# Node updates of a graph network in groups of five blocks, with the node's own part and the resets moved into the projection

## The chip, the cores and the metric

The kernel runs on one core of a Trainium2 chip. A core has a matrix engine (TensorE, "PE" in the profile, its weight loads "PEld"), a vector engine (VectorE, "DVE"), a scalar engine (ScalarE, "ACT"), a general engine (GpSimd, "POOL") and a queue engine (SyncE, "SP"). The metric is the device time of one execution in microseconds.

## The reference

Four graph networks run one after the other on 3125 nodes and 103125 edges, sorted by target, with 64 features a node. Each is followed by a residual and a layer norm. The change touches only the third, which has three layers; for layer `l`:

```
m    = relu(concat([x[src], edge_attr]) @ msg_W[l] + msg_b[l])
aggr = segment_sum(m, dst) * inv_cnt
h    = concat([aggr, x]) @ agg_W[l] + agg_b[l]
x    = l2norm(relu(h))              # h / max(sqrt(sum(h*h)), 1e-12)
if l < 2:
    edge_attr = relu(concat([x[src], x[dst], edge_attr]) @ edge_W[l] + edge_b[l])
```

The product with `agg_W[l]` is a sum of two: `aggr` by its first 64 rows and the node's own `x` by its last 64 rows.

## The kernel before

Nodes lie in `S.NB` = 25 blocks of 128, block `b` of `G.x` being 128 partitions by 64 features. Edges are taken in 202 tiles of 512. The kernel is a row of phases. Each phase is a block of code for each engine, and a barrier of all engines, with the clearing of the phase's semaphores, stands between two phases. So within a phase engines run against each other through semaphores, and nothing of one phase overlaps the next.

A layer of the third network (tags A, B, C for `l` = 0, 1, 2) has four phases:

1. `project_phase`. For each block, TensorE turns `G.x` (L385) to get the block with its features in the partitions, ScalarE copies that to `xT` (L411), TensorE multiplies by the layer's weights `wcat` (L391), and VectorE copies the product from PSUM into `table` (L437). `wcat` has 64 columns for layer A and 192 for B and C. SyncE stores the table to DRAM in groups of seven blocks (L368), for the gathers of the edges. Beside it, ScalarE and VectorE split each value of a block into three bf16 numbers, `node_parts`: ScalarE casts (L402), VectorE takes the rest (L428), ScalarE casts the rest (L406), VectorE takes the last one (L432). Their order in each engine is written out: ScalarE does the copy of block `b`, then the first cast of `b-3` and the second of `b-5`; VectorE does the table copy of `b`, then the rest of `b-4` and the last part of `b-6`. Four buffers (`U`) go round.
2. `first_window_phase`. VectorE alone: it copies two small vectors (`window`, `base_cur`) and sets `G.acc` (69 partitions by 3200) to zero (L327, L328, L330).
3. `edge_phase`. The messages of all edges, summed by target into `G.acc`, with the sums of block `b` in columns `b*128` to `b*128+127` (features in the partitions).
4. `node_update_phase`. For each block TensorE turns `G.x` (L1755), multiplies the sums by `w_sum` (L1747) and the turned block by `w_self` (L1749); ScalarE copies the turned block (L1766); VectorE scales by `inv_cnt` and adds the bias (L1774), then adds the own part (L1776). Two buffers go round. After all 25 blocks VectorE does the relu, the square, the sum of each row, the floor and the reciprocal and the last product on all blocks at once (L1779 to L1787), with a square root on ScalarE (L1768) between. Layer C adds `x0` (L1789). `link(...)` makes VectorE wait for its own last instruction.

The updated `G.x` goes into the next layer's projection, or, after layer C, in the norm phase. The matrices for all layers are loaded in `setup_phase` by DMAs that ScalarE's queue issues.

Of the kernel before, what the change touches and what calls it, by code (L numbers as in the profile page):

```python
# [6 lines left out]
ALU = mybir.AluOpType  # L7
ACT = mybir.ActivationFunctionType
# [332 lines left out]
def project_phase(nc, S, G, tag, wcat, wcols, outs, parts=None, spread=None):  # L341
# [3 lines left out]
    with ExitStack() as ctx:  # L345
# [10 lines left out]
        spread_clear, spread_in = sem("spread_clear" + tag), sem("spread_in" + tag)  # L356
        groups = [(b, min(b + GROUP, S.NB)) for b in range(0, S.NB, GROUP)]
        with nc.Block() as block:
# [14 lines left out]
            @block.gpsimd  # L373
            def _(pool):
                if spread:
                    pool.memset(spread[0], 0.0).then_inc(spread_clear, 1)

# [21 lines left out]
            def _(act):  # L399
                def first(b):  # L400
                    act.wait_ge(tb, b + 1)
                    act.copy(parts[:, b, 0:D], origin(b)).then_inc(p1_ok, 1)  # L402
# [13 lines left out]
                if parts is not None:  # L416
                    for b in range(S.NB - 3, S.NB + 2):
                        if b < S.NB:
                            first(b)
                        second(b - 2)  # L420

            @block.vector
            def _(dve):
                def remainder(b):
# [3 lines left out]
                    dve.tensor_tensor(rest[b % U][:, :], origin(b), parts[:, b, 0:D], ALU.subtract).then_inc(r1_ok, 1)  # L428
# [4 lines left out]
                for u in range(U):  # L433
                    dve.memset(xT[u][D:D + 1, :], 1.0).then_inc(ones, 1)
                for b in range(S.NB):
# [1293 lines left out]
def node_update_phase(nc, S, G, tag, w_sum, w_self, bias, out):  # L1729

    with ExitStack() as ctx:
        sb = lambda name, shape, dt: ctx.enter_context(nc.sbuf_tensor(name + tag, shape, dt))
        sem = phase_semaphores(nc, ctx, tag)
        xT = [sb(f"u_xT{u}", [D, P], F32) for u in (0, 1)]
        hid, square = sb("u_hid", [P, S.NB, D], F32), sb("u_square", [P, S.NB, D], F32)
        norm = sb("u_norm", [P, S.NB], F32)
        ps_t = [ctx.enter_context(nc.psum_tensor(f"ps_ut{tag}{u}", [P, 512], F32)) for u in (0, 1)]
        ps_m = [ctx.enter_context(nc.psum_tensor(f"ps_um{tag}{u}", [P, 512], F32)) for u in (0, 1)]
        turned, copied, product, scaled, taken, chain, sq_ok, root_ok = (
            sem("u_" + n) for n in ("turned", "copied", "product", "scaled", "taken", "chain", "sq", "root"))  # L1740
        with nc.Block() as block:
            @block.tensor
            def _(pe):
                def multiply(b):
                    if b >= 2:
                        pe.wait_ge(taken, b - 1)
                    pe.matmul(ps_m[b % 2][:, 0:D], G.acc[0:D, b * P:(b + 1) * P], w_sum, start=True, stop=True)  # L1747
                    pe.wait_ge(copied, b + 1)
                    pe.matmul(ps_m[b % 2][:, D:2 * D], xT[b % 2][:, :], w_self, start=True, stop=True).then_inc(product, 1)  # L1749

                for b in range(S.NB):

                    if b >= 2:
                        pe.wait_ge(copied, b - 1)
                    pe.transpose(ps_t[b % 2][0:D, 0:P], G.x[:, b, :], G.ident[:, :]).then_inc(turned, 1)  # L1755
                    if b >= 1:
                        multiply(b - 1)
                multiply(S.NB - 1)

            @block.scalar  # L1760
            def _(act):
                for b in range(S.NB):
                    act.wait_ge(turned, b + 1)
                    if b >= 2:
                        act.wait_ge(product, b - 1)
                    act.copy(xT[b % 2][:, :], ps_t[b % 2][0:D, 0:P]).then_inc(copied, 1)  # L1766
                act.wait_ge(sq_ok, 1)
                act.activation(norm[:, :], norm[:, :], ACT.Sqrt).then_inc(root_ok, 1)  # L1768

            @block.vector  # L1770
            def _(dve):
                for b in range(S.NB):
                    dve.wait_ge(product, b + 1)
                    dve.scalar_tensor_tensor(hid[:, b, :], ps_m[b % 2][:, 0:D], G.inv_cnt[:, b:b + 1], bias, ALU.mult, ALU.add).then_inc(scaled, 1)  # L1774
                    dve.wait_ge(scaled, b + 1)
                    dve.tensor_tensor(hid[:, b, :], hid[:, b, :], ps_m[b % 2][:, D:2 * D], ALU.add).then_inc(taken, 1)  # L1776
                dve.wait_ge(taken, S.NB)
                link = Chain(dve, chain)
                link(dve.tensor_scalar(hid[:, :, :], hid[:, :, :], 0.0, None, ALU.max))  # L1779
                link(dve.tensor_tensor(square[:, :, :], hid[:, :, :], hid[:, :, :], ALU.mult))  # L1780
                link(dve.reduce_sum(norm[:, :], square[:, :, :], axis=AX.X))

                link(dve.tensor_scalar(norm[:, :], norm[:, :], 1e-24, None, ALU.max))
                dve.sem_inc(sq_ok, 1)
                dve.wait_ge(root_ok, 1)
                link(dve.reciprocal(norm[:, :], norm[:, :]))
                link(dve.tensor_tensor(G.x[:, :, :], hid[:, :, :], norm[:, :].unsqueeze(2).broadcast_to([P, S.NB, D]), ALU.mult))  # L1787
                if out:
                    link(dve.tensor_tensor(G.y[:, :, :], G.x[:, :, :], G.x0[:, :, :], ALU.add))  # L1789
# [17 lines left out]
def gnn_program(nc, x, src, dst, edge_attr_16, edge_attr_64, W_node, W_edge, attn_src, attn_dst, ln_gamma, ln_beta,  # L1807
# [13 lines left out]
    with ExitStack() as ctx:  # L1821
# [14 lines left out]
                  "table_w0": D, "table_w1": 3 * D, "table_w2": 3 * D, "msg0": P, "msg1": P, "msg2": P, "edge0": P, "edge1": P,  # L1836
# [139 lines left out]
```

## Time and profile before

| | |
|---|---|
| median of 3 runs | 4562.31 us (4559.87 to 4562.45) |
| the profiled execution | 4549.42 us, its span 4547.6 us |
| mean granted TensorE clock | 0.916 of full speed |
| PE, PEld busy | 3718.7 us (82%), 3266.1 us (72%) |
| DVE busy | 3371.4 us (74%) |
| ACT busy | 1731.6 us (38%) |
| POOL busy | 2808.4 us (62%) |

The busy shares are means over the whole span. The phases of the change are short stretches with their own bounds, so they are read from the trace by time. Three kinds of rows are used below. A row of busy time by stretch has the stretch's start and end and its length, then for PE, PEld, DVE, ACT and POOL the busy us (and the instructions), then the granted clock (0.50 is 1.2 GHz, 1.00 is 2.4 GHz), the DMA share and GB/s. A row of the timeline has its start and its length in us, the engine (SPq is SyncE's queue), line, operation, output and inputs with their shapes, how many in a row, and in brackets how long the engine had been idle and what ended that. A row of a group has the count, then either the shortest, median and longest ns with first and last start, or busy us, mean ns and idle us before.

The span is counted from the first to the last instruction; the execution's time is 1.8 us more.

### The profile page before, as it was taken

How to read it: one execution, taken by the hardware profiler on the slowest of the kernel's cores; microseconds unless marked ns; L12 is line 12 of the kernel's file. 1: busy time of each engine (PE TensorE's matmuls, PEld its weight loads, DVE VectorE, ACT ScalarE, POOL GpSimd, SP SyncE). 2: the span in 40 equal slices, each digit the busy share in tenths (PEclk: the TensorE clock that was granted, in tenths of full speed). 3: DMA queues.
4: the chain of work that ended last, by engine and by line, in shares of the span. 5: the costliest groups of instructions: out<-in, count | busy, mean ns of one | idle time of the engine just before them, and what ended most of it. 6: DMA issues, size and time to landing. Idle time of an engine off the chain costs nothing. (4 is left out here: it accounts for less than half of the span.)

```text
span 4547.6 us, 118014 instructions
## 1 busy us (share of the span) xinstructions
PE 3718.7 (82%) x33436; PEld 3266.1 (72%) x33436; DVE 3371.4 (74%) x10023; ACT 1731.6 (38%) x5964; POOL 2808.4 (62%) x2947
## 2 busy tenths in 40 slices
PE   2888888888595777777768889898879888888877
PEld 1677767777594666666657888888858888888777
DVE  5788888888756777767737778777657777777565
ACT  0555555555213444444322333333323333333220
POOL 0777777777003777777717777777717777777500
PEclk9999999999697999999959999999959999999879
DMA  1111111111002333333324444444322322222100
GB/s 29 37 35 35 35 35 35 35 35 30 8 2 58 98 99 100 99 95 99 101 54 128 125 124 133 123 129 127 114 73 86 88 85 85 86 85 86 51 1 9
DMA packets 397961, 328.77 MB, mean 72 GB/s; under 512 B 189467, under 2 KB 347474, under 8 KB 397796
## 3 DMA queue, kind: packets, MB, share of 16 engines
q1 hardware_dynamic: 301322, 182.28, 13.9%
q0 software_dynamic: 93440, 143.92, 12.7%
q8 instruction: 79, 1.29, 0.1%
q10 hardware_dynamic: 3034, 0.56, 0.1%
q14 instruction: 86, 0.70, 0.0%
HBM read 251.73 MB, written 74.75 MB: 72 GB/s over the span
## 5 line engine op out<-in xcount | busy, mean ns | idle before, releaser
L575 POOL DMA_INDIRECT s_rows<-table,s_index x808 | 773.5, 957 | 246.9 <-issue 217.0
L1076 PE MATMUL ps_p<-parts,adj 128*128 128x192 bf16 (+1 forms) x3750 | 334.2, 249 | 67.1 <-DVE parts L1154 64.4
L1076 PEld LDWEIGHTS ps_p<-parts,adj 128*128 128x128 fp8e4 x3750 | 321.1, 118 | 80.1 <-issue 41.0
L696 ACT ACTIVATE s_away<-iota_p,src_neg 128x128 f16<-128x128 f16 x808 | 255.3, 386 | 0.0
L758 PE MATMUL ps_counts<-s_ohkey,s_ohsrc 128*128 128x500 f16 x808 | 214.2, 389 | 40.6 <-issue 40.1
L604 DVE TENSOR_SCALAR s_ohkey<-iota_key,s_key 128x500 f16<-128x500 f16 x808 | 243.3, 362 | 0.0
L740 PE MATMUL ps_turned<-iota_key,iota_p 128*128 128x256 f16 x1212 | 178.3, 287 | 37.4 <-PEq L134 37.4
L625 DVE TENSOR_TENSOR adj<-adj,ps_counts 128x500 f32 x202 | 134.0, 664 | 53.0 <-issue 52.1
L740 PEld LDWEIGHTS ps_turned<-iota_key,iota_p 128*128 128x128 f16 x1212 | 124.6, 103 | 54.5 <-issue 37.6
L716 ACT ACTIVATE s_mdiag<-stack_id,s_mcol 80x20 f32<-80x20 f32 x202 | 62.6, 310 | 212.6 <-DVE s_mcol L631 211.1
L1399 POOL DMA_INDIRECT e_rows0B<-src_table,e_index0B x104 | 99.8, 960 | 70.5 <-ACT e_index3B L1522 39.1
L1399 POOL DMA_INDIRECT e_rows0C<-table_c,e_index0C x104 | 98.9, 951 | 71.0 <-ACT e_index3C L1522 39.6
L758 PEld LDWEIGHTS ps_counts<-s_ohkey,s_ohsrc 128*128 128x128 f16 x808 | 72.5, 107 | 93.4 <-issue 50.5
L1389 POOL MEMSET e_ea_lastA<- 128x256 f32 x1 | 0.3, 311 | 220.5 <-POOLq L134 220.5
L631 DVE TENSOR_REDUCE s_mcol<-ps_masked 80x1 f32<-80x512 f32 x202 | 136.0, 673 | 0.6 <-PE ps_masked L776 0.4
L1399 POOL DMA_INDIRECT e_rows0A<-src_table,e_index0A x116 | 109.5, 944 | 42.6 <-issue 32.5
L799 PEld LDWEIGHTS ps_sums<-s_oh,s_msg 128*69 128x69 f32 x1616 | 134.2, 150 | 1.3 <-DVE acc L671 0.6
L701 ACT ACTIVATE s_ohsrc<-s_away 128x512 f16<-128x512 f16 x202 | 127.2, 630 | 16.9
L1399 POOL DMA_INDIRECT e_rows3A<-src_table,e_index3A x116 | 110.0, 949 | 37.6 <-issue 31.4
L799 PE MATMUL ps_sums<-s_oh,s_msg 128*69 128x20 f32 x1616 | 132.6, 218 | 0.5 <-DVE acc L671 0.5
L1399 POOL DMA_INDIRECT e_rows4A<-src_table,e_index4A x116 | 109.6, 945 | 36.4 <-issue 35.8
L1399 POOL DMA_INDIRECT e_rows2A<-src_table,e_index2A x116 | 109.9, 948 | 35.3 <-issue 33.2
(1017 smaller groups left out, 13800.1 us busy)
## 6 DMA issues: line engine op xcount, KB each, us to landing
s_rows<-table,s_index POOLq DMA_INDIRECT x808
adj<-turned_counts SPq DMA_DIRECT2D x25, 400.0 KB
s_ea<-in_edge_attr_dram SPq DMA_DIRECT2D x201, 32.0 KB
e_ea0A<-in_edge_attr_dram SPq DMA_DIRECT2D x29, 128.0 KB
e_ea1A<-in_edge_attr_dram SPq DMA_DIRECT2D x29, 128.0 KB
e_ea2A<-in_edge_attr_dram SPq DMA_DIRECT2D x29, 128.0 KB
e_ea3A<-in_edge_attr_dram SPq DMA_DIRECT2D x29, 128.0 KB
e_ea4A<-in_edge_attr_dram SPq DMA_DIRECT2D x29, 128.0 KB
```

The costliest lines, as they stand in the source:

```text
L575: pool.indirect_dma_start(rows[q][:, j, :], None, table0, bass.IndirectOffsetOnAxis(ap=index[q][:, j:j + 1], axis=0)).then_inc(rows_in[q], 16)
L604: ins = dve.tensor_scalar(ohkey[q][j][:, :], G.iota_key[:, :], key[:, bass.ds(t, 1), j], None, ALU.is_equal)
L625: dve.tensor_tensor(window, window, ps_a[:, 0:S.NB * W], ALU.add).then_inc(adj_ok, 1)
L631: dve.reduce_max(mcol[q][:, :], ps_m[0:H * W, :], axis=AX.X).then_inc(mcol_ok, 1)
L696: ins = act.activation(away[q][:, j, :], G.iota_p[:, :], ACT.Abs, bias=G.src_neg[:, bass.ds(t, 1), j])
L701: act.activation(ohsrc[q][:, :, :], away[q][:, :, :], ACT.Relu, bias=1.0, scale=-1.0).then_inc(src_ok, 1)
L716: act.activation(mdiag[q][:, :], G.stack_id[0:H * W, :], ACT.Identity, scale=mcol[q][:, 0:1]).then_inc(mdiag_ok, 1)
L740: pe.matmul(out, G.iota_p[:, :], G.iota_key[:, 0:columns], start=True, stop=True)
L758: ins = pe.matmul(ps_a[:, 0:S.NB * W], ohsrc[q][:, j, :], ohkey[q][j][:, :], start=(j == 0), stop=(j == J - 1))
L799: ins = pe.matmul(ps_w[0:C0 + 1, 0:W], msg[q][:, j, :], oh[q][:, j, :], start=(j == 0), stop=(j == J - 1))
L1076: ins = pe.matmul(ps[n % NPS][:, 0:n_cols], weights[:, b, m * P:(m + 1) * P], parts[(k - 1) % 2][:, b, 0:n_cols], start=(b == 0), stop=(b ...
L1399: pool.indirect_dma_start(rows[q][:, j, :], None, table, bass.IndirectOffsetOnAxis(ap=index[q][:, j:j + 1], axis=0)).then_inc(rows_in[q], 16)
```

## The change

The node's own part `x @ agg_W[l][64:128] + agg_b[l]` becomes 64 more columns of the projection's weights. They land in `table` beside the others, aren't stored to DRAM, and at the projection's end ScalarE copies them over `G.x`, which nothing else reads until the update. The update then has one fp32 matmul for each block, five blocks to a PSUM bank, and VectorE and ScalarE work on five blocks (128x320) at a time; relu and square go to ScalarE. The two copies and the zeroing of `first_window_phase` go into the projection, the zeroing on GpSimd. The bias is loaded as one row (1x64) in place of a broadcast (128x64).

```diff
-def project_phase(nc, S, G, tag, wcat, wcols, outs, parts=None, spread=None):
+def project_phase(nc, S, G, tag, wcat, wcols, outs, parts=None, spread=None, own=None):
...
             @block.gpsimd
...
+                if own is not None:
+                    pool.memset(G.acc[:, :], 0.0).then_inc(fresh, 1)
+                    pool.wait_ge(fresh, 3)
...
             @block.scalar
...
+                if own is not None:
+                    act.wait_ge(tb, S.NB)
+                    act.wait_ge(p3_ok, S.NB)
+                    act.copy(G.x[:, :, :], table[:, :, own:own + D]).then_inc(own_ok, 1)
+                    act.wait_ge(own_ok, 1)
...
             @block.vector
...
+                if own is not None:
+                    dve.tensor_copy(G.window[:, :], G.iota_w[:, :]).then_inc(fresh, 1)
+                    dve.tensor_copy(G.base_cur[:, :], G.base_i[:, :]).then_inc(fresh, 1)
...
-def node_update_phase(nc, S, G, tag, w_sum, w_self, bias, out):
+def node_update_phase(nc, S, G, tag, w_sum, out):
...
+                for g, (b0, b1) in enumerate(groups):
+                    for b in range(b0, b1):
+                        ins = pe.matmul(ps[g][:, (b - b0) * D:(b - b0 + 1) * D], G.acc[0:D, b * P:(b + 1) * P], w_sum, start=True, stop=True)
+                    ins.then_inc(product, 1)
...
+                def combine(g):
+                    n = (groups[g][1] - groups[g][0]) * D
+                    dve.wait_ge(product, g + 1)
+                    dve.tensor_tensor(span(hid, g), ps[g][:, 0:n].rearrange("p (b c) -> p b c", c=D), wide(G.inv_cnt, g), ALU.mult).then_inc(scaled, 1)
+                    dve.wait_ge(scaled, g + 1)
+                    dve.tensor_tensor(span(hid, g), span(hid, g), span(G.x, g), ALU.add).then_inc(summed, 1)
+
+                def lengths(g):
+                    dve.wait_ge(square_ok, g + 1)
+                    dve.reduce_sum(norm[:, groups[g][0]:groups[g][1]], span(square, g), axis=AX.X).then_inc(norm_ok, 1)
...
+                link(dve.tensor_scalar(norm[:, :], norm[:, :], 1e-24, None, ALU.max))
+                dve.wait_ge(root_ok, 1)
+                link(dve.reciprocal(norm[:, :], norm[:, :]))
+                for g in range(NG):
+                    dve.tensor_tensor(span(G.x, g), span(hid, g), wide(norm, g), ALU.mult).then_inc(unit_ok, 1)
+                    if out:
+                        dve.wait_ge(unit_ok, g + 1)
+                        dve.tensor_tensor(span(G.y, g), span(G.x, g), span(G.x0, g), ALU.add).then_inc(x_ok, 1)
...
+                for g in range(NG):
+                    act.wait_ge(summed, g + 1)
+                    act.activation(span(hid, g), span(hid, g), ACT.Relu).then_inc(relu_ok, 1)
+                    act.wait_ge(relu_ok, g + 1)
+                    act.activation(span(square, g), span(hid, g), ACT.Square).then_inc(square_ok, 1)
+                act.wait_ge(chain, 1)
...
-                        project_phase(nc, S, G, "ABC"[l], wt[f"table_w{l}"][0:D + 1, 0:width], width, outs, parts, spread)
-                        first_window_phase(nc, S, G, "ABC"[l], [G.acc[:, :]])
+                        project_phase(nc, S, G, "ABC"[l], wt[f"table_w{l}"][0:D + 1, 0:width + D], width + D, outs, parts, spread, width)
```

On TensorE, the update of layer A stands before like this, the three matmuls of a block repeated (`ps_ut` is the turned block, `ps_um` the two products):

```order
L1755 MATMUL ps_utA<-ident,x 64x128 x2
L1747 MATMUL ps_umA<-weights,acc 128x64
L1749 MATMUL ps_umA<-weights,u_xT0A 128x64
L1755 MATMUL ps_utA<-ident,x 64x128
L1747 MATMUL ps_umA<-weights,acc 128x64
L1749 MATMUL ps_umA<-weights,u_xT1A 128x64
```

After the change it is one row. The rows behind it are already layer B's projection, whose product has 256 columns now:

```order
L1760 MATMUL ps_uA<-weights,acc 128x64 x25
L1755 UNCONDITIONAL_BRANCH
L381 UNCONDITIONAL_BRANCH
L388 MATMUL ps_tB<-ident,x 64x128 x3
L394 MATMUL ps_mB<-weights,xTB 128x256
```

Of 75 matmuls 25 stay, and none of them waits for ScalarE's copy or for VectorE.

On VectorE, the same phase's last block and tail stand before like this:

```order
L1774 SCALAR_TENSOR_TENSOR u_hidA<-ps_umA,inv_cnt,weights 128x64
L1776 TENSOR_TENSOR u_hidA<-u_hidA,ps_umA 128x64
L1779 TENSOR_SCALAR u_hidA<-u_hidA 128x1600
L1780 TENSOR_TENSOR u_squareA<-u_hidA 128x1600
L1781 TENSOR_REDUCE u_normA<-u_squareA 128x25
L1783 TENSOR_SCALAR u_normA<-u_normA 128x25
```

After the change the end of it (the last two of five groups, then the tail) is:

```order
L1768 TENSOR_TENSOR u_hidA<-ps_uA,inv_cnt 128x320
L1770 TENSOR_TENSOR u_hidA<-u_hidA,x 128x320
L1774 TENSOR_REDUCE u_normA<-u_squareA 128x5
L1768 TENSOR_TENSOR u_hidA<-ps_uA,inv_cnt 128x320
L1770 TENSOR_TENSOR u_hidA<-u_hidA,x 128x320
L1774 TENSOR_REDUCE u_normA<-u_squareA 128x5 x2
L1782 TENSOR_SCALAR u_normA<-u_normA 128x25
L1784 RECIPROCAL u_normA<-u_normA 128x25
L1786 TENSOR_TENSOR x<-u_hidA,u_normA 128x320 x5
```

The sum of the squares of a group now stands one group behind its product, and the relu and the square of all blocks are gone from this engine.

On ScalarE, the end of layer A's projection stands after the change like this (the casts of the last blocks, then the new copy):

```order
L405 CAST node_partsA<-tabA 128x64
L409 CAST node_partsA<-prestA 128x64
L405 CAST node_partsA<-tabA 128x64
L409 CAST node_partsA<-prestA 128x64 x3
L427 COPY x<-tabA 128x1600
```

The copy is the last instruction of the phase on its engine, behind every cast.

## Rows read from the trace of the kernel before

**Rows 1.** Busy time by engine in layer A's update and layer B's projection.
```profile
2306.70:2349.50 42.80, 34.57 (x125) 26.15 (x125) 19.58 (x56) 6.66 (x26) 0.00 (x0) 0.50 0.00 1
2350.40:2381.00 30.60, 25.43 (x75) 16.65 (x75) 16.32 (x79) 14.12 (x75) 0.31 (x1) 0.50 0.57 131
```

**Rows 2.** The same view, two stretches of 38 us inside layer B's edge phase.
```profile
2920.00:2958.00 38.00, 33.39 (x282) 30.84 (x280) 26.90 (x64) 10.39 (x39) 28.86 (x31) 0.82 0.41 120
2958.00:2996.00 38.00, 34.34 (x338) 32.23 (x339) 29.83 (x76) 13.71 (x49) 28.85 (x31) 1.00 0.44 128
```

**Rows 3.** Node update: first matmul, VectorE's 25 scalings, two last multiplications.
```profile
2306.80 0.63 PE L1755 MATMUL ps_utA<-ident,x 128*64 128x128 f32 x2 [2.39 <-PEq L134]
...
L1774 DVE SCALAR_TENSOR_TENSOR u_hidA<-ps_umA,inv_cnt,weights x25: 282/284/285, 2308.5 to 2341.4; 128x64 f32<-128x64 f32 x25
...
3333.30 0.63 PE L1747 MATMUL ps_umB<-weights,acc 64*128 64x64 f32 x2
3333.73 0.63 PE L1749 MATMUL ps_umB<-weights,u_xT0B 64*128 64x64 f32 x2
```

**Rows 4.** Timeline, tail of layer A's update, and the last addition of layer C's.
```profile
2346.72 0.18 DVE L1783 TENSOR_SCALAR u_normA<-u_normA 128x25 f32<-128x25 f32 x1
...
2347.60 1.83 DVE L1787 TENSOR_TENSOR x<-u_hidA,u_normA 128x1600 f32<-128x1600 f32 x1
...
4341.02 1.82 DVE L1789 TENSOR_TENSOR y<-x 128x1600 f32<-128x1600 f32 x1
```

**Rows 5.** Timeline, one two-block round of layer B's projection.
```profile
2357.52 0.98 PE L391 MATMUL ps_mB<-weights,xTB 65*128 65x192 f32 x2
...
2358.54 0.36 DVE L437 COPY tabB<-ps_mB 128x192 f32<-128x192 f32 x1 [0.75 <-PE ps_mB L391]
2358.81 0.22 DVE L428 TENSOR_TENSOR prestB<-x,node_partsB 128x64 f32<-128x64 f32 x1
...
2359.06 0.24 ACT L406 CAST node_partsB<-prestB 128x64 bf16<-128x64 f32 x1 [0.69 <-DVE prestB L428]
...
2359.61 0.98 PE L391 MATMUL ps_mB<-weights,xTB 65*128 65x192 f32 x2
```

**Rows 6.** VectorE's table copies by width: ns min/median/max, first to last start.
```profile
L437 DVE COPY tabA<-ps_mA x25: 223/225/225, 1392.6 to 1411.1; 128x64 f32<-128x64 f32 x25
L437 DVE COPY tabB<-ps_mB x25: 357/358/358, 2353.0 to 2377.3; 128x192 f32<-128x192 f32 x25
```

**Rows 7.** Timeline, layer A: projection's end, first window, start of the edge phase.
```profile
1412.50 0.61 DVE L432 TENSOR_TENSOR node_partsA<-prestA,node_partsA 128x64 bf16<-128x64 f32 x3
1414.28 0.18 DVE L327 COPY window<-iota_w 128x20 f32<-128x20 f32 x1 [1.16 <-PEq L134]
...
1418.90 0.19 ACT L1507 COPY e_src_nowA<-src_f 128x4 f32<-128x4 f32 x1 [6.04 <-PEq L134]
```

**Rows 8.** Timeline, layer B: last store's issue, first window, start of the edge phase.
```profile
2380.19 0.54 SPq L368 DMA_DIRECT2D dst_table<-tabB  x1
2384.16 0.18 DVE L327 COPY window<-iota_w 128x20 f32<-128x20 f32 x1 [4.71 <-PEq L134]
...
2388.78 0.19 ACT L1507 COPY e_src_nowB<-src_f 128x4 f32<-128x4 f32 x1 [9.59 <-PEq L134]
```

**Rows 9.** Single instructions of other widths on ACT, DVE and POOL.
```profile
L701 ACT ACTIVATE s_ohsrc<-s_away 128x512 f16<-128x512 f16 x202 | 127.2, 630 | 16.9
...
1426.29 0.42 DVE L1484 TENSOR_TENSOR e_msg0A<-ps_mA,e_rows0A 128x256 f32<-128x256 f32 x1 [0.18 <-DMA e_rows0A<-src_table,e_index0A]
...
L376 POOL MEMSET y<- 128x256 f32 x2 | 0.6, 312 | 104.3 <-POOLq L134 104.3
...
L566 POOL MEMSET s_ea_last<- 128x64 f32 x1 | 0.2, 151 | 103.7 <-POOLq L134 103.7
```

**Rows 10.** Timeline, start of layer B's projection on POOL and DVE.
```profile
2350.48 0.31 POOL L376 MEMSET y<- 128x256 f32 x1 [50.05 <-POOLq L134]
2350.57 0.59 DVE L434 MEMSET xTB<- 1x128 f32 x4 [1.15 <-PEq L134]
```

More of the change, by code:

```diff
@@ L355, in project_phase @@
         origin = (lambda b: G.x[:, b, :]) if spread else (lambda b: table[:, b, :])
-        spread_clear, spread_in = sem("spread_clear" + tag), sem("spread_in" + tag)
+        spread_clear, spread_in, fresh, own_ok = (sem(n + tag) for n in ("spread_clear", "spread_in", "fresh", "own"))
         groups = [(b, min(b + GROUP, S.NB)) for b in range(0, S.NB, GROUP)]
@@ L401, in first @@
                     act.wait_ge(tb, b + 1)
-                    act.copy(parts[:, b, 0:D], origin(b)).then_inc(p1_ok, 1)
+                    act.copy(parts[:, b, 0:D], origin(b)[:, 0:D]).then_inc(p1_ok, 1)
                 def second(b):
@@ L427, in remainder @@
                     dve.wait_ge(p1_ok, b + 1)
-                    dve.tensor_tensor(rest[b % U][:, :], origin(b), parts[:, b, 0:D], ALU.subtract).then_inc(r1_ok, 1)
+                    dve.tensor_tensor(rest[b % U][:, :], origin(b)[:, 0:D], parts[:, b, 0:D], ALU.subtract).then_inc(r1_ok, 1)
                 def third(b):
@@ L1726, in _ @@
                          ([(1, pick_mixed), (0, sources_mixed), (0, turn_picked)] if mixed else []), TURNS, stop=stop)
-def node_update_phase(nc, S, G, tag, w_sum, w_self, bias, out):
+def node_update_phase(nc, S, G, tag, w_sum, out):
+    PER = 5
     with ExitStack() as ctx:
@@ L1733, in node_update_phase @@
         sem = phase_semaphores(nc, ctx, tag)
-        xT = [sb(f"u_xT{u}", [D, P], F32) for u in (0, 1)]
         hid, square = sb("u_hid", [P, S.NB, D], F32), sb("u_square", [P, S.NB, D], F32)
         norm = sb("u_norm", [P, S.NB], F32)
[L1737 to L1740, printed above, removed]
+        groups = [(b, min(b + PER, S.NB)) for b in range(0, S.NB, PER)]
+        NG = len(groups)
+        ps = [ctx.enter_context(nc.psum_tensor(f"ps_u{tag}{g}", [P, 512], F32)) for g in range(NG)]
+        product, scaled, summed, relu_ok, square_ok, norm_ok, chain, root_ok, unit_ok, x_ok = (
+            sem("u_" + n) for n in ("product", "scaled", "summed", "relu", "square", "norm", "chain", "root", "unit", "x"))
+        span = lambda a, g: a[:, groups[g][0]:groups[g][1], :]
+        wide = lambda a, g: a[:, groups[g][0]:groups[g][1]].unsqueeze(2).broadcast_to([P, groups[g][1] - groups[g][0], D])
         with nc.Block() as block:
@@ L1743, in _ @@
             def _(pe):
[L1744 to L1757, printed above, removed]
@@ L1760, in _ @@
             @block.scalar
             def _(act):
[L1762 to L1767, printed above, removed]
-                act.activation(norm[:, :], norm[:, :], ACT.Sqrt).then_inc(root_ok, 1)
[L1770 to L1789, printed above, removed]
@@ L1856, in gnn_program @@
                     copies.append((wt[f"edge{l}"][k * D:(k + 1) * D, k * D:(k + 1) * D], edge_W[l, 2 * D:3 * D, :]))
-            copies += [(wt[f"sum{l}"][0:D, :], agg_W[l, 0:D, :]), (wt[f"self{l}"][0:D, :], agg_W[l, D:2 * D, :]),
-                       (wt[f"bias{l}"], everywhere(agg_b[l, :]))]
+            own = 3 * D if l else D
+            copies += [(wt[f"sum{l}"][0:D, :], agg_W[l, 0:D, :]), (wt[f"table_w{l}"][0:D, own:own + D], agg_W[l, D:2 * D, :]),
+                       (wt[f"table_w{l}"][D:D + 1, own:own + D], flat(agg_b[l, :]))]
             c = 0 if l == 0 else D
@@ L1939, in gnn_program @@
                         nc.all_engine_barrier()
-                    node_update_phase(nc, S, G, "ABC"[l], wt[f"sum{l}"][0:D, :], wt[f"self{l}"][0:D, :], wt[f"bias{l}"], l == 2)
+                    node_update_phase(nc, S, G, "ABC"[l], wt[f"sum{l}"][0:D, :], l == 2)
             norm_phase(nc, S, G, "2", False, G.x)
```

17 lines of the change are left out of this document (14 added, 3 removed).

## The prediction

> **What bounds the kernel now.** I read the busy time by stretch first. The edge phases are most of a layer and the change leaves them alone. In two neighbouring stretches of 38 us the clock is 0.82 and 1.00 and TensorE gets 282 and 338 matmuls done, but GpSimd is busy 28.86 and 28.85 us on 31 and 30 gathers [rows 2]. The gathers pace that phase, so a little more or less of anything else changes nothing there. The stretches at the layers' seams are another matter, since each phase ends in a barrier and whatever ends last in it is paid in full. In layer A's update TensorE is busy 34.57 of 42.80 us, at a clock of 0.50 throughout, with VectorE at 19.58 and ScalarE at 6.66 [rows 1]. There a matmul taken away is time taken away. The projection of layer B is a chain over three engines (TensorE 25.43, VectorE 16.32, ScalarE 14.12 of 30.60 us, clock 0.50 again) [rows 1], and `first_window_phase` is a phase of one engine. So the sum is made seam by seam.
>
> **The update.** Before: the first matmul starts at 2306.80 and VectorE's 25 scalings run from 2308.5 to 2341.4 [rows 3], 1.37 us a block, which is TensorE's three products. The last product over all blocks starts at 2347.60 and takes 1.83 [rows 4]. From first matmul to end that is 42.6 us.
>
> After: 25 products of 128 weights by 64 columns without a wait. Two such products stand 0.43 us apart where no transpose lies between them (3333.30, 3333.73), and each pair of passes takes 0.63 [rows 3]. The last one starts 24 x 0.43 = 10.3 us after the first and VectorE can take group 5 at 11.0. VectorE on 320 columns: 256 columns take 0.42 [rows 9] and 1600 take 1.83 [rows 4], so 1.05 ns a column and 0.49 us. ScalarE on 320: 64 columns take 0.24 [rows 5] and 512 take 0.63 [rows 9], so 0.46. A group costs VectorE three instructions, about 1.5 us, and ScalarE 0.9, both less than the 2.15 in which TensorE makes a group. Groups 1 to 4 are therefore hidden and the last is exposed: 0.49 + 0.49 + 0.46 + 0.46 + 0.49, with five hand-overs of some 0.04, is 2.6, to 13.6. From the floor to the start of the last product it was 0.88 (2346.72 to 2347.60) [rows 4], to 14.5. The last product in five pieces is between 1.83 (as one) and 5 x 0.52 = 2.6; I take 2.1, since instructions of one engine that don't wait for each other overlap a little. That ends at 16.6, so 26.0 less, for A and B each. Layer C had one more addition of 1.82 that began 0.03 after the product (4341.02) [rows 4], 44.5 in all. After, five products and five additions alternate, each addition waiting for its product: 4.7 (bounds 3.7 and 5.2), ending at 19.2, so 25.3 less. Together **77.3 us less**. ScalarE's relu and square are added work, but behind TensorE except for the last group. If that cover went (0.43 falling below 0.3), VectorE's 1.5 a group would be next.
>
> **The first window.** From its first copy to the first instruction of the edge phase it is 1414.28 to 1418.90 in layer A [rows 7] and 2384.16 to 2388.78 in B [rows 8], 4.62 both times: the work, one barrier and one clearing of semaphores. The projection keeps the barrier that stood ahead of it. Taking C as B, **13.9 us less**. The zeroing now runs on GpSimd: 256 columns take 0.312 and 64 take 0.151 [rows 9], so 3200 take 2.8 us, under a phase of 22 us or more in which GpSimd has nothing else but 0.31 of `y` [rows 10]. The two small copies stand on VectorE ahead of its first table copy, which waits for TensorE anyway. Uncovered they would be 0.4 a layer.
>
> **The wider projection.** The table copies of A (64 columns) start 18.5 us apart from first to last, those of B (192) 24.3 [rows 6]. That is 0.77 and 1.01 a block, so 0.12 a block for 64 columns, 3.0 us a layer. But B's pace comes from a round over two blocks: product 2357.52, table copy 2358.54, rest 2358.81, cast 2359.06, next product 2359.61, 2.09 us [rows 5]. In this round stand one product's 0.98, all of it columns at most (0.33 for 64 more), and one table copy (0.358 for 192 against 0.225 for 64 [rows 6], so 0.07 for 64 more). That bounds it at 0.20 a block, 4.9 us. I take 3.7 for B and for C, between the two, since the product's latency is part columns and part fixed. For A the same 3.0 is the upper bound and the table copy alone (0.07 a round, 0.8 us) the lower; I take 2.1, since two 64-column products already stand 0.43 apart [rows 3], so part of the columns hides behind the loading of 128 weights.
>
> At the end ScalarE copies 1600 columns: 0.24 + 1536 x 0.87 ns = 1.6 us, behind the last cast and the last part. In A the last part ends at 1413.11 and the next phase's first instruction comes 1.17 later [rows 7]. No store is waited for there, so the copy lies on the path: 1.6 more. In B the phase is held by its stores: the last is issued at 2380.19 and the next phase starts at 2384.16 [rows 8], so it had landed at about 2383.0. The parts end as far behind the last table copy as in A (2377.3 + 2.0 = 2379.3), and the copy at 2380.9. Hidden, with 2 us to spare. The same in C. Together **11.1 us more** (2.1 + 1.6 + 3.7 + 3.7).
>
> The bias row in the setup is shorter, with as many DMAs; I put it at nothing, as no later phase reads it for long.
>
> **Sum.** 77.3 + 13.9 - 11.1 = 80.1 us less. The profiled execution took 4549.4, so 4469 for one like it; the median of the runs is 12.9 above the profiled one, and I take the difference from the median: 4562.3 - 80.1 = **4482 us**. 0.2% (9 us) is about what a measurement can tell from no change here.
>
> **Rule against row.** The granted clock is 0.50 through 34.57 us of nearly gapless fp32 matmuls [rows 1], so I price the 25 that stay at 1.2 GHz. The Trainium skill (TensorE: Matmul & The Clock Gate, Part 1: The HAM clock gate) says that sustained matmul activity releases the throttle. By it the shortened stream could reach 2.4 GHz. The trace disagrees for this stream; what it would give is the second case below.
>
> **The cases.**
> 1. As summed, 4482, with 4474 to 4490 from its bounds (projection 3.0 to 4.9 a layer in B and C and 0.8 to 3.0 in A, tails of the update, some us from run to run). Chance 0.66.
> 2. TensorE is granted 1.00 in the update, because no transposes and hand-overs break the stream. Then 0.43 becomes 0.22, VectorE's 1.5 a group paces it, and each update loses another 3.3: 4472. If the projection rose too, its round would lose up to half of 0.98, some 6 us a layer: 4466 at the least. Against it stands the clock in [rows 1]. Chance 0.08.
> 3. GpSimd's zeroing holds up VectorE. VectorE's memset of `xT` starts 0.09 after GpSimd's of `y` and takes 0.59 [rows 10]; the zeroing would run from 2350.8 to 2353.6, and if the two small copies had to wait for its end, VectorE would come to the first table copy (2353.0 [rows 6]) 0.9 late. Three times that is 3 us, partly taken up by the ring of four buffers: 4485. The Trainium skill (SBUF — State Buffer, section "SBUF: two separate sides") has the reason: VectorE's two-port copies and GpSimd share one pair of ports by an exclusive lock. No row of before shows the two long enough together. Chance 0.13.
> 4. The first window's gain is given back. Something ran unseen in its 4.62 us (engines reaching the next phase's code, stores landing), and the edge phase begins that much later: 13.9 lost, 4496. For it: B's stores land only 1.2 us before the window starts. Against it: A has no such landing, and the same 4.62. Chance 0.08.
> 5. The other side: the edge phases lose the clock. They start after an idle TensorE at 0.50 now, and with the seam shorter they might stay there. At half clock TensorE's 338 matmuls of a 38 us stretch [rows 2] would need up to 68, so 30 lost in 38. Beyond some 100 us of half clock over the three layers together the 80 are gone; at twice that the time is 4640. Against it: at 0.82 nothing was lost, and the clock is already 0.50 ahead of those phases [rows 1]. Chance 0.03. That the gain is just eaten up to within 0.2% I give 0.02.
>
> **Range.** 4466 to 4500 holds cases 1 to 4. Faster 0.95, same 0.02, slower 0.03.
>
> **What would show it.** Right: in the update 25 products 0.43 apart, the phase some 16.6 us from first matmul to last product; table copies of B and C about 1.16 us apart in the mean; the edge phase starting about 1.2 us after ScalarE's copy in A and after the last store's landing in B; edge phases as long as before. Wrong: a clock above 0.50 at the seams, a VectorE copy of `window` or a GpSimd zeroing far longer than 0.2 and 2.8 us, ScalarE's 1600 columns well over 1.6, or an edge phase whose GpSimd pace changes.

## The result: 4478.81 us, and where it came from

| | us | runs |
|---|---|---|
| before, same chip | 4562.38 (4559.87 to 4567.49) | 4 |
| changed | 4478.81 (4476.62 to 4486.37) | 4 |
| ratio | 0.9818, 95% interval 0.9801 to 0.9835 | |
| forecast | 4482 (4466 to 4500) | |

It became 1.8% faster, 83.6 us between the medians. The profiled executions give the ledger below. A seam's first part runs from the projection's first VectorE instruction (the memset of `xT`) to the edge phase's first on ScalarE (the copy into `e_src_now`), its second from the update's first matmul to the first VectorE instruction of the next phase.

| us | before | changed | difference | forecast |
|---|---|---|---|---|
| A: projection to edge phase | 28.42 | 27.79 | -0.63 | -0.9 |
| A: update | 43.77 | 17.56 | -26.21 | -26.0 |
| B: projection to edge phase | 38.21 | 36.22 | -1.99 | -0.9 |
| B: update | 43.66 | 17.55 | -26.11 | -26.0 |
| C: projection to edge phase | 38.76 | 37.86 | -0.90 | -0.9 |
| C: update | 45.46 | 20.20 | -25.26 | -25.3 |
| sum of the seams | 238.28 | 157.18 | **-81.1** | **-80.1** |
| edge phases A, B, C | 2715.08 | 2716.62 | +1.5 | 0 |
| ahead of layer A, and behind the update of C | 1594.24 | 1601.10 | +6.9 | 0 |
| span | 4547.6 | 4474.9 | -72.7 | |

The last two rows above the span are code that the change leaves alone. How far they move of themselves shows in the twelve profiled executions of this case (two here, ten below): layer A starts between 1388.7 and 1396.4 us, in the one shown here the latest, and the edge phase of B takes 910.0 to 917.2. So the seams are compared to 0.1 us and the rest only by medians of several runs. The changed kernel run once more (the last experiment) gave 4476.58 against 4557.44 us, 80.9 less.

Busy time by stretch of the changed kernel, as in [rows 1] and [rows 2]: layer A's update, layer B's projection, and 38 us inside B's edge phase.

```profile
2311.00:2328.00 17.00, 10.92 (x50) 10.74 (x50) 9.57 (x22) 4.92 (x11) 0.00 (x0) 0.50 0.00 0
2328.50:2363.30 34.80, 29.82 (x75) 17.00 (x75) 20.29 (x81) 15.84 (x76) 3.01 (x2) 0.50 0.53 122
2938.00:2976.00 38.00, 32.98 (x322) 30.60 (x321) 30.44 (x74) 12.62 (x46) 28.85 (x31) 1.00 0.45 127
```

TensorE's records in the update fall from 125 to 50 and its busy time from 34.57 to 10.92 us, at the same clock of 0.50. The projection has one more ScalarE instruction and VectorE busy 4 us more. In the edge phase GpSimd is busy 28.85 of 38 us on 31 instructions, just as before.

The groups of the update (shortest, median and longest ns, first and last start), then its tail in the timeline, which answer to [rows 3] and [rows 4]:

```profile
L1760 PE MATMUL ps_uA<-weights,acc x50: 417/417/464, 2311.1 to 2321.6; 64*128 64x64 f32 x50
L1768 DVE TENSOR_TENSOR u_hidA<-ps_uA,inv_cnt x5: 490/490/490, 2313.5 to 2322.0; 128x320 f32<-128x320 f32 x5
```

```profile
2322.01 0.49 DVE L1768 TENSOR_TENSOR u_hidA<-ps_uA,inv_cnt 128x320 f32<-128x320 f32 x1 [0.72 <-PE ps_uA L1760]
2322.54 0.49 DVE L1770 TENSOR_TENSOR u_hidA<-u_hidA,x 128x320 f32<-128x320 f32 x1
...
2323.06 0.47 ACT L1798 ACTIVATE u_hidA<-u_hidA 128x320 f32<-128x320 f32 x1 [1.16 <-DVE u_hidA L1770]
2323.57 0.47 ACT L1800 ACTIVATE u_squareA<-u_hidA 128x320 f32<-128x320 f32 x1
2324.07 0.49 DVE L1774 TENSOR_REDUCE u_normA<-u_squareA 128x5 f32<-128x320 f32 x1 [0.64 <-ACT u_squareA L1800]
2324.59 0.18 DVE L1782 TENSOR_SCALAR u_normA<-u_normA 128x25 f32<-128x25 f32 x1
...
2325.48 2.10 DVE L1786 TENSOR_TENSOR x<-u_hidA,u_normA 128x320 f32<-128x320 f32 x5
```

Each of the five groups waits for TensorE (0.72 in the bracket). The last one then goes from engine to engine uncovered, and the last product ends at 2327.58, 16.5 us after the first matmul. The forecast said 16.6.

The table copies (before: [rows 6]), then the two ends that answer to [rows 7] and [rows 8]:

```profile
L448 DVE COPY tabA<-ps_mA x25: 267/291/292, 1399.1 to 1419.5; 128x128 f32<-128x128 f32 x25
L448 DVE COPY tabB<-ps_mB x25: 398/425/425, 2331.6 to 2359.2; 128x256 f32<-128x256 f32 x25
```

```profile
1420.93 0.61 DVE L440 TENSOR_TENSOR node_partsA<-prestA,node_partsA 128x64 bf16<-128x64 f32 x3
1421.63 1.52 ACT L427 COPY x<-tabA 128x1600 f32<-128x1600 f32 x1 [0.35 <-DVE node_partsA L440]
...
1424.16 0.19 ACT L1518 COPY e_src_nowA<-src_f 128x4 f32<-128x4 f32 x1 [1.00 <-PEq L134]
```

```profile
2361.25 0.55 SPq L368 DMA_DIRECT2D dst_table<-tabB  x1
2361.49 1.52 ACT L427 COPY x<-tabB 128x1600 f32<-128x1600 f32 x1 [0.35 <-DVE node_partsB L440]
...
2364.84 0.19 ACT L1518 COPY e_src_nowB<-src_f 128x4 f32<-128x4 f32 x1 [1.83 <-PEq L134]
```

In A the edge phase begins 1.0 us after the copy's end: the copy lies on the path. In B it begins 1.83 after, held by the stores: the copy had some 0.8 us to spare there, where the forecast had 2.

The start of B's projection (before: [rows 10]) has a surprise:

```profile
2328.53 0.31 POOL L376 MEMSET y<- 128x256 f32 x1 [23.88 <-POOLq L134]
2328.62 0.59 DVE L442 MEMSET xTB<- 1x128 f32 x4 [1.04 <-PEq L134]
2328.78 2.76 POOL L378 MEMSET acc<- 69x3200 f32 x1
...
2329.24 2.33 DVE L444 COPY window<-iota_w 128x20 f32<-128x20 f32 x1
...
2329.32 2.35 DVE L445 COPY base_cur<-base_i 1x202 int32<-1x202 int32 x1
...
2331.60 0.40 DVE L448 COPY tabB<-ps_mB 128x256 f32<-128x256 f32 x1
```

A copy of 128x20 that took 0.18 us [rows 7, 8] takes 2.33 beside GpSimd's zeroing, and both copies end with the zeroing, at 2331.54 to 2331.67. The first table copy comes 3.0 us after the phase's start, where it was 2.5. Whether that costs anything is for an experiment.

### The profile page after: what moved, and what is told of

Same layout as the page of the kernel before. It is cut to its first block and busy times, and to the rows that moved or that the text cites. A ratio compares the mean times of both kernels' runs of the same rounds, so it can differ in the third digit from the quotient of the medians.

```text
span 4474.9 us, 117290 instructions
## 1 busy us (share of the span) xinstructions
PE 3659.0 (82%) x33211; PEld 3218.9 (72%) x33211; DVE 3346.2 (75%) x9922; ACT 1730.9 (39%) x5922; POOL 2824.9 (63%) x2950
## 5 line engine op out<-in xcount | busy, mean ns | idle before, releaser
L1410 POOL DMA_INDIRECT e_rows5A<-src_table,e_index5A x116 | 109.8, 946 | 35.4 <-issue 33.8
```

What stands on the lines that cost most here:

```text
L1410: pool.indirect_dma_start(rows[q][:, j, :], None, table, bass.IndirectOffsetOnAxis(ap=index[q][:, j:j + 1], axis=0)).then_inc(rows_in[q], 16)
```

## The experiments

My theory: the update is TensorE's string of fp32 matmuls, so what counts is that 50 of 75 are gone; the window phase's 4.6 us are a second, separate gain; the wider projection is the price. Rivals: the gain is the grouping (fewer, wider instructions on VectorE); VectorE paces the update now; the window phase's gain is given back; the slow copies cost time.

**1. The window phase put back**, and its three resets taken out of the projection (all else as changed).

```diff
-                if own is not None:
-                    pool.memset(G.acc[:, :], 0.0).then_inc(fresh, 1)
-                    pool.wait_ge(fresh, 3)
...
+                        first_window_phase(nc, S, G, "ABC"[l], [G.acc[:, :]])
```

> The changed kernel with first_window_phase put back behind each projection and its three resets taken out of it. My theory (a phase of its own costs its work, one barrier and one clearing, 4.62 us a layer in the trace of before, and inside the projection the resets are almost free): the three seams get 4.6 longer each, less 0.3 to 0.5 for VectorE's first table copy, which no longer comes late behind the small copies; some 4491 against the changed kernel's 4479, and the projections' first table copy 0.3 to 0.5 us earlier after the phase's start. Rival (the first window's gain is given back in the edge phase): within 3 us of the changed kernel, with the edge phases shorter by what the window phase takes.

Measured: 4496.42 us, ratio to the kernel before 0.9875 (0.9859 to 0.9892). From the projection's start to the edge phase it took 32.16, 40.84 and 42.14 us, so 4.37, 4.62 and 4.28 more than the changed kernel: 13.3 together, and the update is the same (17.56). The time stands 5 us above my 4491; the edge phases of this execution, 884.85, 917.17 and 923.85 us, are 9.3 longer together than the changed kernel's, not shorter as the rival wants. Layer B's timeline:

```profile
2360.55 0.18 DVE L327 COPY window<-iota_w 128x20 f32<-128x20 f32 x1 [3.43 <-PEq L134]
2360.64 0.25 DVE L328 COPY base_cur<-base_i 1x202 int32<-1x202 int32 x1
2361.50 2.73 DVE L330 MEMSET acc<- 69x3200 f32 x1 [0.61 <-issue]
2365.17 0.19 ACT L1512 COPY e_src_nowB<-src_f 128x4 f32<-128x4 f32 x1 [6.43 <-PEq L134]
```

The zeroing is 2.73 of the 4.62; the rest is its lead and one barrier. The gain is given back only in small part, 0.25 us in A and 0.3 in C. In A most of that is the last table copy: 22.93 us after the phase's start here, 23.13 in the changed kernel. In C the cause is not shown. From `window` to the edge phase, layer C took longer than B already in the kernel before:

```profile
3377.18 0.18 DVE L327 COPY window<-iota_w 128x20 f32<-128x20 f32 x1 [4.85 <-PEq L134]
...
3382.21 0.19 ACT L1507 COPY e_src_nowC<-src_f 128x4 f32<-128x4 f32 x1 [10.14 <-PEq L1928]
```

That is 5.03 us, 0.4 more than in B. L1928 is one more barrier of all engines, ahead of layer C's edge phase alone; the change leaves it in place.

**2. The own part back in the update, in groups of five.** The transposes, ScalarE's copies and the second product return, by groups; the projection has its old width and no copy; the window phase stays out.

```diff
...
+                        if b + 1 < S.NB:
+                            turn(b + 1)
                         cols = slice((b - b0) * D, (b - b0 + 1) * D)
                         pe.matmul(ps[g % 2][:, cols], G.acc[0:D, b * P:(b + 1) * P], w_sum, start=True, stop=True)
+                        pe.wait_ge(copied, b + 1)
+                        ins = pe.matmul(ps_o[g % 2][:, cols], xT[b % 2][:, :], w_own, start=True, stop=True)
+                        ins.then_inc(multiplied, 1)
+                    pe.wait_ge(multiplied, b1)
+                    pe.sem_inc(product, 1)
...
```

> The changed kernel with the own part back in the update (a transpose and a second product for each block, grouped by five as the rest), the projection as wide as before and without the copy at its end; resets stay in the projection. My theory (TensorE paces the update, three products a block at 1.37 us): the update is 38 to 41 us from first matmul to end, only 2 to 4 less than before, though VectorE and ScalarE work on five blocks at a time; projections 3.3 to 3.8 us shorter than in the changed kernel; in all some 4535 to 4545. Rival (the gain of the update came from fewer and wider instructions on VectorE): update near 20 us, in all below 4500.

Measured: 4550.65 us, ratio 0.9997 (0.9987 to 1.0007). The update took 44.93 us, longer than before's 43.77, so my 38 to 41 missed, and with it 4535 to 4545 for the whole. TensorE in layer A:

```profile
2310.35 0.69 PE L1769 MATMUL ps_uA<-weights,acc 64*128 64x64 f32 x2
...
2311.80 0.69 PE L1769 MATMUL ps_uA<-weights,acc 64*128 64x64 f32 x2
...
2316.76 0.69 PE L1771 MATMUL ps_uoA<-weights,u_xT1A 65*128 65x64 f32 x2
2317.57 0.49 DVE L1781 TENSOR_TENSOR u_hidA<-ps_uA,inv_cnt 128x320 f32<-128x320 f32 x1 [6.55 <-PEq L1774]
...
2317.75 0.39 PE L1760 MATMUL ps_utA<-ident,x 128*64 128x128 f32 x1 [0.30 <-PE ps_uoA L1771]
```

A block takes 1.45 us against 1.37 before, and TensorE comes half a microsecond late at each group's end (2317.75, where 1.45 a block from 2315.79 would give 2317.24), where the wait on `multiplied` stands that I added: 25 x 0.08 and 5 x 0.5 are 4.5 us, more than grouping saves in the tail. So this kernel doesn't price grouping by itself. What it does show is that a grouped update with its 75 matmuls takes no less than an ungrouped one, and 27.4 us more than the changed one. In return the three projections are 3.67, 2.69 and 3.36 us shorter than the changed kernel's, 9.7 together.

**3. Every product of the update issued twice.**

```diff
+                        pe.matmul(ps[g][:, (b - b0) * D:(b - b0 + 1) * D], G.acc[0:D, b * P:(b + 1) * P], w_sum, start=True, stop=True)
                         ins = pe.matmul(ps[g][:, (b - b0) * D:(b - b0 + 1) * D], G.acc[0:D, b * P:(b + 1) * P], w_sum, start=True, stop=True)
```

> The changed kernel with each of the update's 25 products done twice into the same place (the same output). My theory (TensorE paces the update at 0.43 us a product): 25 more products at 0.43, each update 10.7 us longer, 32 us in all: 4511. Rival (VectorE or ScalarE pace it, about 2.1 us a group for other reasons): doubling is partly hidden and costs under 5 us a layer. Second rival (a denser stream wins the full clock): the granted clock of the stretch rises over 0.50 and the cost is half, 16 us in all.

Measured: 4508.38 us, ratio 0.9904 (0.9887 to 0.992); the updates took 28.23, 28.22 and 30.87, each 10.67 more. That is 25 x 0.427: nothing hides a product, and VectorE doesn't pace the update. The stretch of the doubled string:

```profile
2305.20:2326.80 21.60, 21.58 (x100) 21.39 (x100) 5.12 (x11) 3.76 (x8) 0.00 (x0) 0.50 0.00 1
```

TensorE is busy 21.58 of 21.60 us on fp32 products alone, and the granted clock stays at 0.50 (1.2 GHz).

**4. The changed kernel block by block**: 25 scalings, additions, relus, squares and sums of 64 columns in place of five of 320, with eight PSUM banks going round.

```diff
...
-                    dve.tensor_tensor(span(hid, g), ps[g][:, 0:n].rearrange("p (b c) -> p b c", c=D), wide(G.inv_cnt, g), ALU.mult).then_inc(scaled, 1)
...
+                    dve.tensor_tensor(hid[:, b, :], ps[b % 8][:, 0:D], G.inv_cnt[:, b:b + 1].broadcast_to([P, D]), ALU.mult).then_inc(scaled, 1)
...
```

> The changed kernel with one product a block as there, but VectorE and ScalarE taking one block at a time (128x64) in place of five (the last product and addition stay in groups). My theory: VectorE's three short instructions with their two waits take 0.6 to 0.75 us a block, more than TensorE's 0.43, so VectorE paces: 15 to 19 us in place of 10.7, less some 1.5 for a shorter last piece; each update 3 to 7 us longer, 4488 to 4500 in all. Rival (TensorE paces and the grouping is worth nothing): no longer than the changed kernel, and rather 1 us a layer shorter for the shorter tail.

Measured: 4487.67 us, ratio 0.9851 (0.9834 to 0.9867); the updates 20.77, 20.76 and 23.38, so grouping is worth 3.2 us a layer (3.21, 3.21, 3.18) of the 26. The scalings of layer A:

```profile
L1769 DVE TENSOR_TENSOR u_hidA<-ps_uA,inv_cnt x25: 213/215/226, 2316.7 to 2331.4; 128x64 f32<-128x64 f32 x25
```

The last one starts 15.4 us after the first matmul (2316.03), against 10.95 in the changed kernel: taken block by block, VectorE paces. The rival "it is the grouping" falls. The two traces divide layer A's 26.1 us: from first matmul to last scaling it was 34.6 us (2306.80 to 2341.4 [rows 3]) and is 10.95, so 23.6 are the matmuls and copies that left. From there to the end of the last product it was 8.03 (to 2349.43 [rows 4]) and is 5.57, so 2.5 are the shorter tail, since relu, square and row sums of the earlier groups are done behind TensorE.

**5. The zeroing after the small copies.** GpSimd waits until VectorE has made both.

```diff
                 if own is not None:
+                    pool.wait_ge(fresh, 2)
                     pool.memset(G.acc[:, :], 0.0).then_inc(fresh, 1)
```

> The changed kernel with GpSimd's zeroing of acc held back until VectorE's two small copies are done. In the changed kernel those copies take 2.1 to 2.35 us each, ending with the zeroing, and the first table copy of a projection comes 0.3 to 0.5 us after its product. My theory (GpSimd's zeroing holds the copies up, and the ring of four buffers takes up most of the delay): the copies take 0.18 and 0.25 us, the first table copy comes 0.3 to 0.5 us earlier after the phase's start, but the last one at most 0.3 earlier, so under 1 us in all; and the zeroing, now beside the table copies out of PSUM, slows neither. Rival (the delay is passed on in full): the last table copy also comes 0.5 us earlier. Second rival (the small copies are slow for a reason of their own, such as their operands): they stay above 2 us.

Measured: 4475.78 us (one run). The groups of the three copies and of the zeroing:

```profile
L445 DVE COPY window<-iota_w x3: 177/178/178, 1392.7 to 3297.4; 128x20 f32<-128x20 f32 x3
L446 DVE COPY base_cur<-base_i x3: 246/246/247, 1392.8 to 3297.5; 1x202 int32<-1x202 int32 x3
L379 POOL MEMSET acc<- x3: 2762/2762/2762, 1393.1 to 3297.8; 69x3200 f32 x3
```

The copies are back at 0.178 and 0.246 us, so it was the zeroing that held them. The first table copy comes 0.5, 0.3 and 0.3 us earlier. The last one comes no earlier (23.1, 30.6 and 30.6 us after the phase's start), and the edge phases begin as before the edit: 27.79, 36.23 and 37.87. The hold-up happens and costs nothing. The Trainium skill (SBUF — State Buffer, section "SBUF: two separate sides") says that a two-port VectorE operation and a GpSimd operation take the shared pair of ports by an exclusive lock, and the other blocks until the first is done; the traces agree, also for a copy of 20 columns.

**6. Groups that get smaller**, so that less is uncovered behind the last matmul.

```diff
-        groups = [(b, min(b + PER, S.NB)) for b in range(0, S.NB, PER)]
+        groups = [(0, 7), (7, 13), (13, 18), (18, 22), (22, 25)]
```

> The changed kernel with the update's five groups of 7, 6, 5, 4 and 3 blocks in place of 5 each. My theory (TensorE paces, and only the last group's five instructions are exposed): TensorE's 25 products end at the same time, the last group's instructions take 0.34 in place of 0.49, but its first must also wait for the work on the group before; 0.6 to 0.9 us less for each update, about 2 us in all. Rival (the groups before the last aren't covered, since their work is wider): no gain or a loss.

Measured: 4475.78 us (one run, by chance the same time as in experiment 5); the updates 16.95, 16.95 and 19.59, each 0.6 less, at the lower end of what I expected. The rival falls: the groups before the last stay covered.

**7. The own part's copy split** between ScalarE (10 blocks) and VectorE (15).

```diff
-                    act.copy(G.x[:, :, :], table[:, :, own:own + D]).then_inc(own_ok, 1)
+                    act.copy(G.x[:, 15:S.NB, :], table[:, 15:S.NB, own:own + D]).then_inc(own_ok, 1)
-                    act.wait_ge(own_ok, 1)
+                    act.wait_ge(own_ok, 2)
...
+                    dve.tensor_copy(G.x[:, 0:15, :], table[:, 0:15, own:own + D]).then_inc(own_ok, 1)
```

> The changed kernel with the copy of the own part over x at each projection's end split: ScalarE copies blocks 15 to 24, VectorE blocks 0 to 14. My theory (that copy of 1.52 us is on the path in layer A, where no store is waited for, and hidden behind the stores' landing in B and C): A's edge phase starts 0.7 to 0.9 us earlier after the last table copy, B's and C's within 0.2 us of the changed kernel. Rival (B and C are also held by the copy): they start 0.7 us earlier too.

Measured: 4469.09 us (one run). A's projection took 27.37, 0.42 less, so my 0.7 to 0.9 missed; B's and C's 36.21 and 37.87, no less.

```profile
1414.14 1.15 DVE L460 COPY x<-tabA 128x960 f32<-128x960 f32 x1
1414.20 0.72 ACT L427 COPY x<-tabA 128x640 f32<-128x640 f32 x1 [0.34 <-DVE node_partsA L440]
...
1416.30 0.19 ACT L1520 COPY e_src_nowA<-src_f 128x4 f32<-128x4 f32 x1 [1.38 <-PEq L134]
```

VectorE took 1.20 ns a column here, ScalarE 1.13 on its part, so the pair ends 1.15 after the start rather than 1.52: the larger part, on VectorE, took longer than I had reckoned. The copy is on the path in A alone: in B and C the stores cover it.

**8. Without the own part in the table** (it is left out: the copies take the old width, and `G.x` gets other columns; the product keeps its width).

```diff
-                    act.copy(G.x[:, :, :], table[:, :, own:own + D]).then_inc(own_ok, 1)
+                    act.copy(G.x[:, :, :], table[:, :, 0:D]).then_inc(own_ok, 1)
...
-                    dve.tensor_copy(table[:, b, :], ps_m[b % U][:, 0:wcols]).then_inc(tb, 1)
+                    dve.tensor_copy(table[:, b, 0:own or wcols], ps_m[b % U][:, 0:own or wcols]).then_inc(tb, 1)
```

> The changed kernel with the 64 more columns computed on TensorE but not copied out of PSUM by VectorE; the last copy puts table columns 0 to 63 over x, so the node's own part is left out of the update. It splits the projection's growth (first to last table copy 27.6 us against 24.3 in B and C, 20.4 against 18.5 in A). My theory (a round over two blocks in which one product and one table copy stand): the copy's share is 0.07 us in each of some 12 rounds, 0.8 us, so first to last is 26.6 to 27.0 in B and C; the rest, 2.3 to 2.7, is the product. Rival (VectorE's wider copy is the larger part): below 26.

Measured: 4465.90 us (one run). The start of B's projection, and its table copies, now as wide as before the change:

```profile
2323.26 0.59 DVE L442 MEMSET xTB<- 1x128 f32 x4 [1.04 <-PEq L134]
...
L448 DVE COPY tabB<-ps_mB x25: 332/358/358, 2326.2 to 2353.2; 128x192 f32<-128x192 f32 x25
```

From first to last it took 27.0 us, at the upper end of what I expected. But first to last is the wrong measure for a split: here and in the changed kernel the first copy comes 3.0 us after the phase's start, behind the zeroing, before the change 2.5, and by experiment 5 the last copy doesn't feel it. Counted from the phase's start, the last table copy comes at 26.8 us before [rows 6, 10], 29.9 here and 30.6 in the changed kernel. So of 3.8 us TensorE's wider product is 3.2 and VectorE's wider copy 0.7.

**9. Experiments 5, 6 and 7 together, and the changed kernel once more**, both on one chip.

> The changed kernel with three edits together: GpSimd's zeroing of the sums waits for VectorE's two small copies, the update's groups hold 7, 6, 5, 4 and 3 blocks, and the own part's copy is split (VectorE takes 15 blocks of it, ScalarE 10). By the looks at each alone, each update should be 0.61 us shorter (16.95, 16.95, 19.59), layer A's projection 0.42 shorter (27.37), the rest as in the changed kernel: 2.2 us less in the seams. If the edits share one wait, less than that. Against the changed kernel on this chip the sum is below the 9 us that a measurement tells, so the medians should not be told apart (within 0.2%), and against the kernel before the ratio should be near 0.982.

> The changed kernel once more, with more rounds. If its gain is what the stretches between the edge phases show, the ratio to the kernel before is 0.9822 (81.1 us of 4555) and at least inside 0.980 to 0.984; the stretches should measure as before to 0.05 us (27.79, 36.22, 37.86; updates 17.56, 17.55, 20.20), and what differs is in the edge phases and ahead of layer A.

Measured: all three edits 4471.20 us (4465.30 to 4471.68), ratio 0.9811 (0.9794 to 0.9827); the changed kernel 4476.58 (4468.92 to 4481.10), ratio 0.9828 (0.9812 to 0.9845). In the seams the three edits give A's projection 27.40 for 27.79 and the updates 16.95, 16.95, 19.59 for 17.57, 17.56, 20.21: 2.2 us, as the single ones add up. The medians differ by 5.4, but the runs and both intervals overlap and the profiled executions stand the other way round (spans 4468.7 and 4467.2), so the times by themselves don't tell the two apart.

## Why the prediction was right in its sum, and which step missed

- **The update, -77.3: right, -77.6.** The products stand 0.43 apart at a clock of 0.50, their spacing sets the pace (experiment 3), and the uncovered tail of the last group has the forecast's parts to 0.1 us. The last product in five pieces took the 2.10 that was taken between 1.83 and 2.6. The reason was right too: removal of matmuls, not wider instructions (experiment 4), with the reservation that experiment 2 carried a wait of its own, and 2.5 us of each 26 are the shorter tail.
- **The first window, -13.9: right in kind, -13.3.** The step that C is as B missed: in the trace of before C's stretch is 5.03 us, of which 0.4 is a barrier that stays. By experiment 1 the phase is worth 4.37 in A, 4.62 in B and 4.28 in C, so up to 0.3 of the 4.62 was given back.
- **The wider projection, +11.1: mis-sized, +9.8**, by difference (-3.5 of the projection rows, and 13.3 for the window). Its parts: the last table copy came 2.5 us later in A (2.1 forecast), of which 0.2 goes with the resets, and 3.8 in B and C (3.7). The copy of `G.x` cost 1.5 in A (1.6) and nothing in B and C, as forecast, though with some 0.8 us to spare in B rather than 2. These parts alone would make the term a little larger than 11.1. What made it smaller is the next step, so that the sum of the seams came out within 1.0 us is in part luck: errors of either sign.
- **The step that failed** is that B's and C's tails behind the last table copy would stay as they were (the forecast held B by its stores, and put down "the same in C"). B's was 6.8 us (2377.34 to 2384.16) and is 5.6 (2359.22 to 2364.84). SyncE issues its last four stores in 3.0 us before and in 2.1 after; the other 0.4 lies between the last store's issue and the next phase.

The first three of layer B's last four stores in the timeline of the kernel before, then the same three in the changed kernel:

```profile
2377.72 0.36 SPq L368 DMA_DIRECT2D src_table<-tabB  x1
2378.12 0.89 SPq L368 DMA_DIRECT2D dst_table<-tabB  x1
2379.06 1.09 SPq L368 DMA_DIRECT2D src_table<-tabB  x1
```

```profile
2359.68 0.36 SPq L368 DMA_DIRECT2D src_table<-tabB  x1
2360.08 0.54 SPq L368 DMA_DIRECT2D dst_table<-tabB  x1
2360.66 0.56 SPq L368 DMA_DIRECT2D src_table<-tabB  x1
```

With the fourth ([rows 8], and the row above for the changed kernel) the issues are 0.36, 0.89, 1.09 and 0.54 us long before, and 0.36, 0.54, 0.56 and 0.55 after. In experiment 2, with the old width and so the old pace, they are 0.36, 0.91, 0.93 and 0.54, and the tail is 6.79 again:

```profile
2374.68 0.91 SPq L368 DMA_DIRECT2D dst_table<-tabB  x1
2375.63 0.93 SPq L368 DMA_DIRECT2D src_table<-tabB  x1
```

With the new width it is 5.6 to 5.7 in every run but experiment 4 (5.9, with the same four issues). So the tail goes with the projection's width. The likely link is its pace: the slower projection leaves more time between the stores (the one before the four had ended 1.6 us earlier, against 1.0 before). No run here changed the pace without the width, so that is argued and not shown, as is why an issue gets longer. In C one issue of 0.91 stays; to the start of the window phase its tail is 6.96 us before and 6.47 in experiment 1, 0.5 shorter.
- **Case 2 (TensorE granted 1.00) fell.** The clock is 0.50 in the update, in the projection, and through 21.6 us without a gap (experiment 3). The Trainium skill (TensorE: Matmul & The Clock Gate, Part 1: The HAM clock gate) says that sustained matmul activity releases the throttle; the traces don't agree for these fp32 products. In the edge phases the clock does reach 1.00 [rows 2]; what tells the two kinds of stretch apart, no run here shows. The case's lower end was added up wrongly: 6 us a layer for the projection, three times, below 4472 is 4454, not 4466, so the range did not hold all of this case.
- **Case 3 (the zeroing holds up VectorE) was half right**: the block is real (copies of 0.18 and 0.25 us take 2.1 to 2.35), but delays the first table copy by 0.3 to 0.5 us rather than 0.9, and the end by nothing (experiment 5). That the ring of four buffers catches up is the likely reason; no run varied the ring.
- **Case 4 fell but for 0.6 us** (experiment 1). **Case 5 fell**: the edge phases took 886.90, 913.03 and 916.69 us for 887.90, 911.01 and 916.17. One misreading changed nothing: [rows 2] has 31 GpSimd instructions in both stretches, not 31 and 30.

The remaining 3.2 us between 4482 and 4478.81 are within what runs differ by; the seams are 1.0 from the forecast, and the repeat gave 80.9 less against the 80.1 forecast.

## What to carry to other kernels

In a phase that ends in a barrier, sum the last engine's instructions from the trace at the clock that the trace grants there: the 25 products forecast at 0.43 us apart stood 0.427 apart. A part of the work that depends only on what the phase before already has in hand (here the product with the node's own features) is cheaper as extra columns of a matmul that runs anyway, 0.09 to 0.15 us a block here, than as a transpose, a copy and a product of its own, about 0.9. And a delay at the head of a pipeline with a ring of buffers is not to be priced at its size: look at whether the last step moves.

## What the runs showed of the hardware

- A VectorE copy of 128x20 from SBUF to SBUF that takes 0.178 us takes 2.33 beside a GpSimd memset of 69x3200, ending with it. VectorE's memsets of 1x128 take the same 0.59 for four. In experiment 5 GpSimd's memset ran beside VectorE's table copies, which read PSUM: it took 2.762 us, and the copies 0.43 as they do without it.
- fp32 products of 128 weights by 64 columns keep TensorE busy 21.58 of 21.60 us and the granted clock stays 0.50.
- SyncE's issue of the same store, the third of B's last four, took 1.09 us before and 0.56 in the changed kernel, where the store before the four had ended 1.6 us earlier rather than 1.0. Whether that spacing is the cause is not shown.
